# Expert lists and gate weights in a sparse feed-forward kernel: who builds them, and how they travel

### What does this kernel compute?

```python
x = x + cross_attention(layernorm(x), ctx)        # 4 x 512 rows of 256, 16 heads
xf = layernorm(x).reshape(2048, 256)
logits = xf @ gate_w.T                            # 8 experts
topk_logits, topk_idx = top_k(logits, 2)
topk_w = softmax(topk_logits)
comb = zeros((2048, 8)).at[arange(2048)[:, None], topk_idx].add(topk_w)
for e in range(8):
    g, u = xf @ wg[e].T, xf @ wu[e].T             # 384 columns each
    out = out + comb[:, e:e + 1] * (silu(g) * u @ w_down[e].T)
shared = silu(xf @ sg_gate.T) * (xf @ sg_up.T) @ sg_down.T
x = x + shared + out
```

### Which lines change?

POOL makes no product and no difference of tensors any more ahead of the tiles. The two products for row numbers and all differences (`w_up` and `w_down` low parts) go to DVE. The three columns for gate weights are dropped: instead, the rows in DRAM are four values longer (260 instead of 256), and hold the two gate weights and the two expert numbers of the row; they are stored by one DMA of 16 bytes a row, gathered with the row, and DVE picks the weight with two small instructions a tile. The high parts of the up weights start before the row lists are ready, the split of the down weights comes after that of the up weights. The router's tables and the down weights' high part change places, so that the router's tables no longer lie under the up weights; the sums are read into the place of the up weights. At the end, the shared expert's result of the last batch is added last.

```diff
-    NCOL = 5
+    NCOL = 2
+    WHO = 2 * TOP_K
...
-        xn_d = nc.dram_tensor("normed_rows", (N + P, D), F32, kind="Internal").ap()
+        xn_d = nc.dram_tensor("normed_rows", (N + P, D + WHO), F32, kind="Internal").ap()
...
         # SyncE
             for c in range(C):
                 sp.dma_start(wup[:, c, :], wupT[c * P:(c + 1) * P]).then_inc(ld_up, DMA)
+            sp.wait_ge(who_ready, TOP_K)
+            sp.dma_start(xn_d[0:N, D:D + WHO].rearrange("(t p) i -> p t i", p=P), who).then_inc(who_stored, DMA)
...
         # POOL
-            pool.wait_ge(hot_tiles, 1)
-            g.tensor_tensor(at_tile[:, :, 0, :], in_tile, per_row(row_of), ALU.mult).then_inc(tiles_built, 1)
-            g.tensor_tensor(at_tile[:, :, 1, :], in_tile, per_row(own_lo), ALU.mult).then_inc(tiles_built, 1)
-            pool.wait_ge(hot_weights, 1)
-            for i in range(3):
-                g.tensor_tensor(at_tile[:, :, 2 + i, :], in_tile, per_row(wpart[:, i]), ALU.mult).then_inc(tiles_built, 1)
-            for m in range(M):
-                pool.wait_ge(dn_hi, m + 1)
-                g.tensor_tensor(wdn_lo[:, m, :], wdn[:, m, :], wdn_hi[:, m, :], ALU.subtract).then_inc(dn_lo, 1)
...
+            pool.wait_ge(who_stored, DMA)
             pool.wait_ge(lists_ready, 1)
...
-            for i in range(1, SPLITS, 2):
-                pool.wait_ge(up_hi, i + 1)
-                g.tensor_tensor(piece(wup_lo, i), piece(wup, i), piece(wup_hi, i), ALU.subtract).then_inc(up_lo, 1)
...
         # PE
             pe.wait_ge(up_lo, SPLITS)
-            pe.wait_ge(dn_lo, M)
...
+            pe.wait_ge(dn_lo, M)          # now ahead of the loop over tiles, after the first three up()
...
         # ACT
-            for b in range(2):
-                for m in range(M):
-                    shared_silu(b, m)
-                    if b == 0:
-                        copy(wdn_hi[:, m, :], wdn[:, m, :]).then_inc(dn_hi, 1)
+            shared_silu(0, 0)
+            shared_silu(0, 1)
             act.wait_ge(ld_up, DMA * C)
+            hi_parts(range(0, 1))
+            shared_silu(0, 2)
+            hi_parts(range(1, 3))
+            for m in range(M):
+                shared_silu(1, m)
+                hi_parts(range(m + 3, m + 4))
+            hi_parts(range(6, SPLITS))
             act.wait_ge(lists_ready, 1)
-            hi_parts(range(0, 2))
+            act.wait_ge(who_stored, DMA)
             for m in range(M):
                 shared_silu(2, m)
-                hi_parts(range(2 * m + 2, 2 * m + 4))
+                copy(wdn_hi[:, m, :], wdn[:, m, :]).then_inc(dn_hi, 1)
...
         # DVE, after the two experts of each row are known
+            for k, i_k in enumerate((i1, i2)):
+                v.tensor_copy(who[:, :, TOP_K + k:TOP_K + k + 1], i_k.rearrange("p (t o) -> p t o", o=1))
+            dve.wait_ge(ex_ready, 1)
+            link(v.tensor_scalar(sm, ex, 1.0, None, ALU.add))
+            v.reciprocal(who[:, :, 0:1], sm.rearrange("p (t o) -> p t o", o=1)).then_inc(who_ready, 1)
+            dve.wait_ge(who_ready, 1)
+            v.tensor_tensor(who[:, :, 1:2], ex.rearrange("p (t o) -> p t o", o=1), who[:, :, 0:1],
+                            ALU.mult).then_inc(who_ready, 1)
             shared_h(0, 0)
...
             shared_h(0, 2)
-            # seven small instructions: weights and their three bfloat16 parts
+            v.tensor_tensor(at_tile[:, :, 0, :], in_tile, per_row(row_of), ALU.mult)
+            v.tensor_tensor(at_tile[:, :, 1, :], in_tile, per_row(own_lo), ALU.mult)
...
             shared_h(1, 1)
+            lo_part(0)
             shared_h(1, 2)
+            lo_part(1)
             dve.wait_ge(hot_full, 1)
...
             shared_y(1)
+            lo_part(2)
+            lo_part(3)
             for m in range(M):
                 shared_h(2, m)
-                lo_part(2 * m)
-            lo_part(SPLITS - 2)
+                lo_part(m + 4)
+            lo_part(SPLITS - 1)
...
+            def weights(t, x, first=False):
+                if not first:
+                    dve.wait_ge(e_wr, t - 1)
+                both = e_w[:, x % 2, :]
+                v.scalar_tensor_tensor(out=both, in0=e_x[:, x, D + TOP_K:D + WHO], scalar=expert_f[:, bass.ds(t, 1)],
+                                       in1=e_x[:, x, D:D + TOP_K], op0=ALU.is_equal, op1=ALU.mult).then_inc(e_w2, 1)
+                dve.wait_ge(e_w2, t + 1)
+                v.tensor_reduce(weight_of[:, bass.ds(t, 1)], both, AX.X, ALU.add).then_inc(e_wr, 1)
...
             rows_lo(0, 0)
             rows_lo(1, 1)
+            weights(0, 0, True)
+            weights(1, 1, True)
             shared_y(2)
             hidden(0, 0)
             rows_lo(2, 0)
+            weights(2, 2)
             hidden(1, 1)
             rows_lo(3, 1)
+            weights(3, 3)
+            for m in range(M):
+                dve.wait_ge(dn_hi, m + 1)
+                v.tensor_tensor(wdn_lo[:, m, :], wdn[:, m, :], wdn_hi[:, m, :], ALU.subtract).then_inc(dn_lo, 1)
             hidden_lo(0, 0)
             hidden(2, 0)
...
-            for b in range(B - 1):
+            for b in range(B):
                 add_sum(1, slice(b * QT, (b + 1) * QT), (y_in[1][b], DMA))
-            shared_y(3)
-            dve.wait_ge(s_yfree, B + 1)
-            add_sum(1, slice(T - QT, T), (y_in[1][B - 1], DMA))
             for c in range(2 * B):
                 dve.wait_ge(y_added, c // 2 + 1)
                 add_sum(0, slice(2 * c, 2 * c + 2), (y_in[0][c // 2], DMA))
+            # then the shared expert's last result, in two halves
```

More of the change, by code:

```diff
@@ L109, in build @@
         expert_of = sb("expert_of", [P, NT], I32)
+        expert_f = sb("expert_f", [P, NT])
         token_of = sb("token_of", [P, NT], I32)
@@ L133, in build @@
         e_xT_lo = sb("e_xT_lo", [P, 2, C, P], F32R)
[L134 to L139, removed]
+        e_x = sb("e_x", [P, NX, D + WHO])
+        e_w = sb("e_w", [P, 2, TOP_K])
         wup_hi = sb("wup_hi", [P, C, E * 2 * HALF], F32R)
@@ L143, in build @@
         wup_lo = sb("wup_lo", [P, C, E * 2 * HALF], F32R)
+        ROUTER = 24 * KB
+        with nc.sbuf_tensor("router", [P, ROUTER], F32) as router:
+            pass
+        wdn_hi = sb("w_down_hi", [P, M, E * D], F32R)
         region, size, used = [attention], [REGION], [0]
@@ L185, in build @@
         bkc = part(2)
-        zeros = part(D)
+        zeros = part(D + WHO)
         xs = [attn, attnT.rearrange("p c (k d) -> p (c k) d", d=D)]
@@ L201, in build @@
         part(2 * 2 * M * P)
-        e_x = part(NX * D).rearrange("p (a d) -> p a d", a=NX)
         e_sg = part(2 * HALF).rearrange("p (a d) -> p a d", a=2)
@@ L205, in build @@
         e_y = xn2T[:, 0, 0:2 * D].rearrange("p (a d) -> p a d", a=2)
-        parts_of(router, ROUTER)
-        y_sum = [part(T * D).rearrange("p (t d) -> p t d", t=T) for _ in range(2)]
-        parts_of(router, ROUTER)
+        y_sum = [wup[:, i, 0:T * D].rearrange("p (t d) -> p t d", t=T) for i in range(2)]
         parts_of(router, ROUTER)
@@ L221, in build @@
         ee = part(E * E).rearrange("p (a b) -> p a b", a=E)
-        tio = part(NT * E).rearrange("p (t e) -> p t e", e=E)
-        tcmp = part(NT * E).rearrange("p (t e) -> p t e", e=E)
         tnum = part(NT)
-        expert_f = part(NT)
         tok = part(NT)
@@ L230, in build @@
         own_lo = part(NJ).rearrange("p (k t) -> p k t", k=TOP_K)
-        wts = part(NJ).rearrange("p (k t) -> p k t", k=TOP_K)
-        wrem = part(NJ).rearrange("p (k t) -> p k t", k=TOP_K)
-        wpart = part(3 * NJ // 2).bitcast(BF16).rearrange("p (i k t) -> p i k t", i=3, k=TOP_K)
+        who = part(T * WHO).rearrange("p (t i) -> p t i", t=T)
         io_slot = part(P // 2).bitcast(BF16)
@@ L239, in build @@
         in_tile = part(NJ * NT // 2).bitcast(BF16).rearrange("p (j t) -> p j t", j=NJ)
-        at_slot = part(NJ * P // 2).bitcast(BF16).rearrange("p (j i) -> p j i", j=NJ)
+        hot = part(NJ * P // 2)
+        at_slot = hot.bitcast(BF16).rearrange("p (j i) -> p j i", j=NJ)
+        tio = hot[:, 0:NT * E].rearrange("p (t e) -> p t e", e=E)
+        tcmp = hot[:, NT * E:2 * NT * E].rearrange("p (t e) -> p t e", e=E)
         at_tile = part(NJ * NCOL * NT // 2).bitcast(BF16).rearrange("p (j c t) -> p j c t", j=NJ, c=NCOL)
@@ L274, in build @@
         added = [sem("added0"), sem("added1")]
-        dn_hi, dn_lo, e_hThi, hot_weights = sem("dn_hi"), sem("dn_lo"), sem("e_hThi"), sem("hot_weights")
-        hot_tiles, tiles_built, hot_read = sem("hot_tiles"), sem("tiles_built"), sem("hot_read")
+        dn_hi, dn_lo, e_hThi = sem("dn_hi"), sem("dn_lo"), sem("e_hThi")
+        hot_read = sem("hot_read")
         y_in = [[sem(f"y_in{i}_{c}") for c in range(B)] for i in range(2)]
         y_added = sem("y_added")
+        who_ready, who_stored, e_w2, e_wr = sem("who_ready"), sem("who_stored"), sem("e_w2"), sem("e_wr")
         up_hi, up_lo, wts_ready, e_xhi = (sem(n) for n in ("up_hi", "up_lo", "wts_ready", "e_xhi"))
@@ L421, in _ @@
```

(81 more changed lines are left out.)

### What did one profiled run look like?

One profiled execution on the slowest core, in us unless ns is written; L12 is line 12 of the kernel. 1 busy time (PEld: TensorE's weight loads), 2 busy tenths in 40 slices (PEclk: granted clock), 3 DMA queues, 4 the chain that ended last, 5 costly groups with the idle time before them and its releaser, 6 DMA issues.

```text
span 574.2 us, 9746 instructions
## 1 busy us (share of the span) xinstructions
PE 473.4 (82%) x2998; PEld 318.4 (55%) x2999; DVE 318.8 (56%) x567; ACT 209.8 (37%) x418; POOL 232.7 (41%) x208
## 2 busy tenths in 40 slices
PE   4536897999889997998898932947999999999991
PEld 2315442474335542464363611716999999999851
DVE  6746473737546573737255898193444444444426
ACT  1213464635445273725743500260332333332210
POOL 7004343313233132311301394483366667666420
PEclk9856898999979998999899985986999999999996
DMA  8749926190908445470239200100144444444368
GB/s 269 175 50 115 335 38 77 38 186 1 111 0 106 115 59 52 60 124 3 84 111 387 89 1 0 38 0 18 30 73 74 73 64 70 69 72 73 39 174 292
DMA packets 41973, 53.72 MB, mean 94 GB/s; under 512 B 4160, under 2 KB 38272, under 8 KB 41312
## 3 DMA queue, kind: packets, MB, share of 16 engines
q1 hardware_dynamic: 31760, 40.59, 32.6%
q0 software_dynamic: 7488, 10.23, 10.7%
q10 hardware_dynamic: 2704, 2.62, 1.3%
HBM read 27.01 MB, written 13.63 MB: 71 GB/s over the span
## 4 chain that ended last, share of the span: by engine, by line
PE 58%; DVE 16%; DMA 8%; ACT 7%; SPq 5%; issue 5%; DVEq 0%; ACTq 0%
DMA attention<-attention 7%; PE set_a L609 5%; PE set_a L905 5%; PE set_a L903 5%; PE set_a L904 5%; PE set_b L639 5%; SPq L381 5%; PE set_a L834 4%; DVE router L1421 4%; ACT attention L1021 4%; PE set_a L660 3%; PE set_b L844 3%; PE set_b L922 3%; PE set_b L629 3%; DVE attention L1244 3%
## 5 line engine op out<-in xcount | busy, mean ns | idle before, releaser
L1244 DVE TENSOR_REDUCE attention<-set_a 128x2 f32<-128x1024 f32 (+2 forms) x96 | 96.7, 1043 | 53.1 <-PE set_a L611 51.1
L1021 ACT ACTIVATE attention<-set_b 128x512 f32<-128x512 f32 (+1 forms) x176 | 87.4, 565 | 67.7 <-PE set_b L629 67.0
L609 PE MATMUL set_a<-attention 96*128 96x512 bf16 (+3 forms) x256 | 67.1, 327 | 30.0 <-DMA attention<-attention 23.4
L508 POOL TENSOR_SCALAR_AFFINE_SELECT attention<-attention 128x512 f32<-128x512 f32 x64 | 40.0, 637 | 115.3 <-ACT attention L1021 115.2
L572 POOL DMA_INDIRECT sum_rows<-moe,token_of x39 | 61.8, 1585 | 50.1 <-issue 27.3
L609 PEld LDWEIGHTS set_a<-attention 96*128 96x128 bf16 x256 | 26.4, 103 | 77.3 <-issue 43.3
L629 PE MATMUL set_b<-attention 99*128 99x512 bf16 (+3 forms) x256 | 60.7, 312 | 9.9 <-ACT attention L1021 5.8
L1455 DVE TENSOR_TENSOR moe<-set_a,moe 128x384 f32<-128x384 f32 x39 | 21.8, 558 | 74.9 <-issue 60.9
L1119 ACT ACTIVATE moe<-set_a 128x384 f32<-128x384 f32 x39 | 19.2, 492 | 105.6 <-PE set_a L905 105.6
L564 POOL DMA_INDIRECT moe<-normed_rows,token_of x39 | 39.9, 1024 | 36.3 <-DVE token_of L1436 15.1
L903 PE MATMUL set_a<-wup_hi,e_xT_hi 128*128 x156 | 52.7, 338 | 0.0
(11 more groups left out here) (166 smaller groups left out, 892.7 us busy)
## 6 DMA issues: line engine op xcount, KB each, us to landing
attention<-attention SPq DMA_DIRECT2D x96, 128.0 KB, 5.5
wup<-in_wupT SPq DMA_DIRECT2D x2, 3072.0 KB, 14.2
sum_rows<-attention SPq DMA_DIRECT2D x2, 2048.0 KB, 13.9
router<-sum_rows SPq DMA_DIRECT2D x8, 512.0 KB, 5.5
attention<-in_ctxT SPq DMA_DIRECT2D x7, 512.0 KB, 5.6
w_down<-in_wdnT SPq DMA_DIRECT2D x3, 1024.0 KB, 7.6
x_res<-in_x SPq DMA_DIRECT2D x4, 512.0 KB, 6.8
out<-x_res ACTq DMA_DIRECT2D x8, 256.0 KB, 3.2
```

The lines of the kernel that those rows point to most:

```text
L609: mm(dst, qstack[0:ROWS, g // 2, h, k * P:w], kstack[0:ROWS, g // 2, h, 0:w], start=True, stop=False)
L1021: nc.scalar.activation(pT[k][:, h:h + heads, :], bank(par)[:, 0:heads * (S - k * P)], ACT.Exp).then_inc(b_free, 1)
L1244: v.tensor_reduce(dst, src, AX.X, ALU.max, negate=True).then_inc(a_free, 1)
```

### What were the times without the change?

| what | value |
|---|---|
| median of three | 575.8 us |
| the profiled execution | 575.96 us |
| its span | 574.2 us |
| PE busy | 473.4 us (82%) |
| DVE busy | 318.8 us (56%) |
| ACT busy | 209.8 us (37%) |
| POOL busy | 232.7 us (41%) |
| mean granted clock of TensorE | 0.915 |

### What did the forecast say?

PE's waits between router and first tile were put down to DVE, and the tiles to PE, busy 60.0 of 60 us. The sum was 575.8 - 30 + 6 = 552 us, range 545 to 562.

### Did it help?

Faster: a run takes 3.5% less time than it did.

The kernel after took 553.67 us (median of four, 552.83 to 557.38), the kernel before 574.85 us (median of four, 572.92 to 576.21). The ratio is 0.965, with an interval of 0.9598 to 0.9703: 21 us less. The profiled execution of after took 557.38 us, the longest of its four, with a span of 555.6 us.

The account below looks back on a forecast made before the run.

Parts of the forecast that it names:

- The first tile 30 us sooner: From router to first tile: the first tile starts at about 369.5 us, not 399.8, 30 us earlier.
- the sixteen one-hots: DVE ahead of the first tile: with POOL quiet they take 2.8 us instead of 21.76, giving back 19 us.
- two products: DVE ahead of the first tile: two products taken over, at full speed about 1.45 us each.
- low parts: DVE ahead of the first tile: eight low parts at full speed, 1.80 us each, 14.4 us.
- The last low part: DVE ahead of the first tile: the last low part done by about 363 us.
- The down product of the shared expert: PE just ahead of the first tile, after the second tile's transposes: 5.3 us of down product.
- the path that was followed: Both engines to the first tile: list product by 341 us, second down product 347, batch 2 up products 358.
- 6 us for the down weights' low parts: Between the first tiles: three low parts on DVE, 2.4 us each, make PE wait, giving back 6 us.
- Two small instructions a tile cost nothing: In the tiles: PE busy 60.0 of 60 us, DVE only 28.35, so 0.4 us a tile costs nothing.
- the longer rows: In the tiles: gathering longer rows costs nothing either.
- The way to slower: Picks delay PE 0.7 us in 39 tiles, late store adds 5 us: 584 us; chance of slower 0.03.
- The end stays: Behind the tiles: the end, with the same adds in another order, keeps its time.

### Why was the prediction right, and where a step of it missed?

The times of stages here are from the profiled executions. The first tile starts with the first matmul of PE on the up weights. The tiles' stretch runs from there to the last shared expert, and most of it is a loop that takes four tiles a pass, the steady loop.

**The main cause: POOL's tensor instructions held DVE up, and PE waited for DVE.** Before, from 330.6 to 350.7 us, POOL had six tensor instructions under way almost without a gap. In that time DVE got only six of its sixteen one-hot instructions (128x128 comparisons that build `at_slot`) done, each as long as the POOL instruction beside it (2.3 or 4.5 us for what takes 0.17 us alone). PE stood idle for 19.8 us behind them, and later for 11.7 us behind the low parts of the up weights, of which DVE made three beside POOL's in 13.1 us together, where one alone had taken 1.80. With POOL's tensor work moved to DVE in the kernel before, and that kernel's format of the weights and late split kept, the kernel took 563.97 us instead of about 575, although DVE had five products and seven differences more; the two waits were 4.4 and 9.3 us. With three POOL differences put into the kernel after, whose result nobody reads, it took 566.92 us instead of 553.67.

**The first tile 30 us sooner: right in sum, by two misses that nearly cancel.** Measured from DVE's copy of the router's logits, the first tile starts 31.3 us sooner (57.5 us instead of 88.8). The terms of the instructions held: the sixteen one-hots 2.69 us (2.8 forecast), two products 1.45 us each (1.45), low parts 1.75 us each (1.80). The last low part was ready at 362.6 us (363), but the logits had come 2.3 us later in that trace, so it was 2.7 us sooner than forecast. The down product of the shared expert behind it was put at 5.3 us, what it takes at full clock; from its start to the first tile it took 7.3 us (363.52 to 370.78), since it began at a granted clock of 0.50 right after a PE wait of 4.95 us. In the trace of before the same product had taken 7.8 us behind the wait of 11.7 us, so that could have been read. Together these misses put the first tile 1 us sooner after the logits than forecast.

Three parts of the 31.3 us were measured. POOL's quiet alone gives 18.5. The earlier start of the up weights' split, which was in the path that was followed though no term of the sum named it, is worth 6.7 us: with it undone the kernel took 561.89 us. The remaining 6.1 us are the difference between the kernel before with POOL's work on DVE and the kernel after with a late split (70.3 and 64.2 us to the first tile). The smaller list product is part of it: DVE's three products for the weights, 4.19 us, are gone, and PE's matmuls of the list take 1.34 us instead of 2.92. These two kernels also differ in where tables lie and in when the down weights are split, so what each of these is worth wasn't isolated.

**Given back, 6 us for the down weights' low parts: right in kind, too small.** The three took 6.68 us (7.2 forecast), and PE waited 6.80 us. What was left out is what PE does after such a wait:

```profile
385.00:388.00 3.00, 2.95 (x13) 0.50 0.00 0
```

In this window of the kernel after (PE busy, matmuls, granted clock, DMA share, GB/s) the granted clock is 0.50, that is 1.2 GHz instead of 2.4, and a down matmul that takes 0.28 us at full clock took 0.41. From the wait's end to the start of the steady loop it took 5.6 us, where the same work took 3.7 before. From the first tile to the start of the steady loop the kernel after needed 19.8 us where before needed 11.0, so 8.9 us were given back. The Trainium skill describes such a gate in TensorE: Matmul & The Clock Gate, section "Part 1: The HAM clock gate": the array runs at half rate after too little work. The trace agrees, with 0.50 right after the wait. With the low parts moved to a place where DVE was idle, the tiles' stretch was 8.5 us shorter.

**"Two small instructions a tile cost nothing": this step failed.** The two instructions, the picks, take the gate weights of a tile out of its gathered rows. That they cost nothing was argued from DVE's 28.35 us in 60, that is, from slack on average. DVE does have the slack (32.33 of 60 us after), yet the stretch of the steady loop is 2.2 us longer, 3.80 us a tile instead of 3.74. Without the picks, and without the gathers' wait for them, the loop was 1.5 us shorter, 3.75 us a tile. The remaining 0.6 us, between 0.01 and 0.02 us a tile, are left for the longer rows and what else changed place, which the forecast had at nothing too.

**The way to slower did not come.** It had the picks delay PE by 0.7 us a tile and the store of small pieces hold up the gathers. The picks cost 0.05 us a tile. The store of 2,048 pieces of 16 bytes was issued at 318.3 us and landed in 6.7 us, while the lists were ready only at 344.6 us. The waits of PE in the kernel after, from the router to the steady loop, are the two told here, and neither is for a gather.

**The end stays: right.** The stretch behind the tiles is 26.8 us instead of 27.4.

Together: 31.3 us gained, 8.9 and 2.2 us given back, 0.6 us gained at the end, makes 20.8 us; the medians differ by 21.2. The forecast of 552 us was 1.7 us low: 5.0 us were missed in the tiles, 1.9 us came from the first tile and the end, and the starting point, 575.8 us then, is 574.85 us with one more execution. What is left is within the spread of the executions. So part of the nearness of 552 to 553.67 is luck, as misses of opposite sign.

### What carries over to other kernels?

An instruction that is far longer than its width explains, and ends with another engine's, may not be slow but held, as the one-hots here were. Look for what GpSimd does in that time, above all where VectorE runs many short instructions, since each POOL tensor instruction let about one of them pass here. A "free" engine is not free if its work holds up another's: 20 us of POOL work cost 19 us of VectorE's time here, and VectorE did the same work in less time (2.23 us instead of 4.47 for a difference of 2048 columns, 1.45 instead of 2.28 for a product). A matmul group behind a wait should be priced at the clock that the trace shows behind such a wait, and not at its time elsewhere. And when work is moved off such an engine, its new place counts: the same 6.7 us cost 8.5 us between two tiles and next to nothing where VectorE waited anyway.

### What did the runs show of the hardware?

- Work with no reader and no waiter is not neutral. Three POOL instructions of 4.4 us, added to the kernel after, made 16 VectorE instructions 6.7 us longer and one product 3.4 us longer.
- Not every VectorE instruction is held. A reciprocal of 16 elements ran inside a POOL product in 0.25 us, while a tensor_scalar and a product of the same 16 elements, before and after it, took 1.88 and 1.92 us.
- The held time counts as busy in the profile. DVE was busy 34.48 of 35 us from 320 to 355 us before the change; that looked like an engine at its limit, and most of it was waiting: the one-hots alone took 19.07 us more than with POOL quiet.
- The Trainium skill says in GPSIMD Engine Reference, section "8. Key points", that VectorE is about twice as fast for elementwise work. Here it was 2.0 times for the f32 difference (4.47 against 2.23 us) and 1.6 times for the bfloat16 product (2.28 against 1.45 us).
